# Zero products for TensorE inside the waits of the first and last steps

**Profiler page.** One profiled execution on the slowest core, in us unless ns is written; L12 is line 12 of the kernel. 1 busy time (PEld: TensorE's weight loads), 2 busy tenths in 40 slices (PEclk: granted clock), 3 DMA queues, 4 the chain that ended last, 5 costly groups with the idle time before them and its releaser, 6 DMA issues.

```text
span 784.4 us, 26749 instructions
## 1 busy us (share of the span) xinstructions
PE 714.3 (91%) x10848; PEld 583.3 (74%) x10848; DVE 540.8 (69%) x1282; ACT 548.0 (70%) x975; POOL 572.2 (73%) x857
## 2 busy tenths in 40 slices
PE   3579899999999999999999999999999999889765
PEld 2367677788788888787888878788788788678554
DVE  5566886777778777777778777777867767456332
ACT  2274777777787786877787786877787685876432
POOL 2468798969777777969777777969778795877320
PEclk9688999999999999999999999999999999999997
DMA  4000101010010101010100101010100101010000
GB/s 147 14 13 18 25 20 16 3 36 10 28 17 16 29 14 30 3 36 9 30 16 15 30 12 31 3 35 10 29 16 2 29 3 29 3 25 7 15 15 14
DMA packets 55611, 16.67 MB, mean 21 GB/s; under 512 B 37696, under 2 KB 54976, under 8 KB 55488
## 3 DMA queue, kind: packets, MB, share of 16 engines
q1 hardware_dynamic: 55488, 14.95, 8.3%
HBM read 6.54 MB, written 4.19 MB: 14 GB/s over the span
## 4 chain that ended last, share of the span: by engine, by line
PE 79%; DVE 9%; ACT 8%; issue 2%; DMA 0%; POOL 0%; SPq 0%; DVEq 0%; ACTq 0%; POOLq 0%
PE D L746 11%; PE D L675 9%; PE bx L774 8%; PE bx L802 8%; PE D L843 8%; PE D L677 7%; PE D L676 6%; PE bo L814 6%; PE D L730 4%; DVE nm L958 3%; PE bx L711 3%; ACT L665 2%; PE bx L797 2%; PE D L828 2%; ACT act L665 2%
## 5 line engine op out<-in xcount | busy, mean ns | idle before, releaser
L958 DVE TENSOR_REDUCE nm<-bx 128x8 f32<-128x512 f32 (+4 forms) x160 | 146.3, 964 | 61.1 <-PE bx L717 50.2
L555 POOL TENSOR_TENSOR psum<-psum,pT 128x368 f32<-128x368 f32 (+1 forms) x192 | 162.9, 848 | 7.5
L648 ACT ACTIVATE pT<-bx 128x1872 f32<-128x1872 f32 x64 | 111.8, 1747 | 21.0 <-PE bx L717 13.7
L746 PE MATMUL D<-wdown,act 128*128 128x128 f32 x768 | 92.8, 278 | 3.4 <-DVE act L917 3.3
L746 PEld LDWEIGHTS D<-wdown,act 128*128 128x128 f32 x768 | 89.0, 192 | 8.4 <-DVE th L910 2.9
L910 DVE SCALAR_TENSOR_TENSOR th<-th,D 128x512 f32<-128x512 f32 x96 | 64.8, 684 | 43.6 <-ACT th L631 43.3
L557 POOL TENSOR_TENSOR psum<-pT 128x128 f32<-128x128 f32 (+2 forms) x160 | 88.3, 569 | 0.0
L631 ACT ACTIVATE th<-D 128x512 f32<-128x512 f32 x96 | 55.8, 592 | 40.2 <-PE D L677 36.3
L917 DVE TENSOR_TENSOR act<-th,D 128x512 f32<-128x512 f32 x96 | 64.6, 683 | 24.6 <-PE D L677 24.1
L774 PE MATMUL bx<-kT,qblk 32*128 32x156 f32 (+3 forms) x2048 | 78.8, 292 | 2.5 <-DVE nm L958 2.5
L774 PEld LDWEIGHTS bx<-kT,qblk 32*128 32x128 f32 x2048 | 69.9, 190 | 9.8 <-issue 5.2
(11 more groups left out here) (141 smaller groups left out, 1692.0 us busy)
## 6 DMA issues: line engine op xcount, KB each, us to landing
x_in<-in_x SPq DMA_DIRECT2D x16, 256.0 KB, 2.9
vblk<-vn SPq DMA_DIRECT2D x256, 16.0 KB, 1.9
out_y<-x SPq DMA_DIRECT2D x16, 256.0 KB, 2.3
w<-in_w SPq DMA_DIRECT2D x2, 256.0 KB, 5.6
bconst<-in_bconst SPq DMA_DIRECT2D x1, 414.0 KB, 4.3
fconst<-in_fconst SPq DMA_DIRECT2D x1, 276.0 KB, 4.0
gate_i<-in_w_gate SPq DMA_DIRECT2D x1, 192.0 KB, 2.9
up_i<-in_w_up SPq DMA_DIRECT2D x1, 192.0 KB, 3.3
```

The lines of the kernel that those rows point to most:

```text
L555: pool.tensor_tensor(to, to, p[0], ALU.add).then_inc(acc_done.sem, 1)
L648: sc.activation(pT[w][:, :, at:at + wide], bxv[:, :, 0:wide], ACT.Exp, scale=HD ** -0.5).then_inc(exp_done.sem, 1)
L746: mm = pe.matmul(to[:, t * D:(t + 1) * D], act[SIDE[w]][:, n, t * P:(t + 1) * P], wdown[:, n], start=(n == 0), stop=(n == CH - 1))
L958: ins = ve.tensor_reduce(nm[w][:, run[0]:run[-1] + 1].rearrange("p b g -> p g b"), bxv[:, :, at:at + wide * len(run)].rearrange("p g (b c) ...
```

**Starting point.**

| what | value |
|---|---|
| time, median of 3 | 785.0 us |
| the profiled execution: its own time | 786.17 us |
| its span | 784.4 us |
| TensorE (PE) busy | 714.3 us, 91% of the span |
| VectorE, ScalarE, GpSimd busy | 540.8, 548.0, 572.2 us |
| share of the chain that ended last | PE 79%, DVE 9%, ACT 8%, issue 2% |
| mean granted TensorE clock | 0.973 of full speed |

**Computes.**

```python
x = x + 0.5 * ffn(layernorm(x), w_gate, w_up, w_down)
x = x + attn_block(layernorm(x), norm1, norm2, wq, wk, wv, wo, w1, b1, w2, b2, ls1, ls2)
x = x + 0.5 * ffn(layernorm(x), w_gate, w_up, w_down)

def ffn(x, w_gate, w_up, w_down):          # int weights times 1/127, hidden 384
    return (silu(x @ w_gate.T) * (x @ w_up.T)) @ w_down.T

def attn_block(x, ...):                    # 16 heads of 8, causal window of 125
    h = layernorm(x) * norm1_w + norm1_b
    Q, K, V = rope(h @ wq.T), rope(h @ wk.T), h @ wv.T
    x = x + (softmax(Q @ K.T / sqrt(8) + mask) @ V) @ wo.T * ls1
    h2 = layernorm(x) * norm2_w + norm2_b
    return x + (gelu(h2 @ w1.T + b1) @ w2.T + b2) * ls2
```

**Modification.** A new part "warm" in TensorE's list issues n products of a 128x128 tile of zeros with 128x512 zeros (bfloat16). For pair 0 they go into bank bo, for a later pair into the first bank of bx once that pair's last exp has read it; neither holds anything that is still wanted. GpSimd sets the zeros first. There are 10 such parts with 96 products: 14, 4, 2, 20, 10, 9, 5 in PE_FIRST, 8, 20, 4 in PE_LAST. TensorE's wait for the first weights moves from its start to its first transpose.

```diff
--- before.py
+++ after.py
@@ -75,11 +75,14 @@
 
 STEPS_GIVEN = 5
 PE_FIRST = (
-    (0, "lnT", "ffn1"), (0, "gate", "ffn1", 0), (0, "gate", "ffn1", 1), (0, "up", "ffn1", 0), (0, "gate", "ffn1", 2),
-    (0, "up", "ffn1", 1), (0, "up", "ffn1", 2), (0, "down", "ffn1"), (0, "lnT", "attn"), (0, "qk", 0), (1, "lnT", "ffn1"),
+    (0, "warm", 14), (0, "lnT", "ffn1"), (0, "warm", 4), (0, "gate", "ffn1", 0), (0, "gate", "ffn1", 1),
+    (0, "up", "ffn1", 0), (0, "gate", "ffn1", 2),
+    (0, "up", "ffn1", 1), (0, "up", "ffn1", 2), (0, "warm", 2), (0, "down", "ffn1"), (0, "warm", 20),
+    (0, "lnT", "attn"), (0, "warm", 10), (0, "qk", 0), (1, "lnT", "ffn1"),
     (0, "qk", 1), (1, "gate", "ffn1", 0), (1, "gate", "ffn1", 1), (1, "up", "ffn1", 0), (1, "gate", "ffn1", 2),
     (1, "up", "ffn1", 1), (1, "up", "ffn1", 2), (0, "max", 0, 0), (1, "down", "ffn1"), (0, "v"), (0, "max", 0, 1),
-    (0, "max", 1, 0), (1, "lnT", "attn"), (0, "max", 1, 1), (0, "nmT", 0), (1, "qk", 0), (0, "main", 0, 0), (1, "qk", 1),
+    (0, "warm", 9), (0, "max", 1, 0), (1, "lnT", "attn"), (0, "warm", 5), (0, "max", 1, 1), (0, "nmT", 0),
+    (1, "qk", 0), (0, "main", 0, 0), (1, "qk", 1),
     (2, "lnT", "ffn1"), (0, "nmT", 1), (0, "main", 0, 1), (2, "gate", "ffn1", 0), (2, "gate", "ffn1", 1),
     (2, "gate", "ffn1", 2), (2, "up", "ffn1", 0), (0, "main", 1, 0), (2, "up", "ffn1", 1), (2, "up", "ffn1", 2),
     (0, "main", 1, 1), (2, "down", "ffn1"), (1, "max", 0, 0), (0, "pv", 0), (1, "v"), (1, "max", 0, 1), (2, "lnT", "attn"),
@@ -121,10 +124,12 @@
     (1, "main", 0, 1), (1, "nmT", 1), (2, "pv", 1), (1, "main", 1, 0), (3, "lnT", "ffn2"), (2, "wo"), (3, "up", "ffn2", 0),
     (3, "gate", "ffn2", 0), (3, "gate", "ffn2", 1), (1, "main", 1, 1), (3, "up", "ffn2", 1), (3, "up", "ffn2", 2),
     (3, "gate", "ffn2", 2), (2, "lnT", "gelu"), (1, "pv", 0), (3, "down", "ffn2"), (2, "w1", 0), (2, "w1", 1), (2, "w1", 2),
-    (2, "w1", 3), (2, "w2"), (1, "pv", 1), (1, "wo"), (2, "lnT", "ffn2"), (2, "gate", "ffn2", 0), (2, "gate", "ffn2", 1),
+    (2, "w1", 3), (2, "w2"), (1, "pv", 1), (1, "warm", 8), (1, "wo"), (2, "lnT", "ffn2"),
+    (2, "gate", "ffn2", 0), (2, "gate", "ffn2", 1),
     (2, "up", "ffn2", 0), (2, "gate", "ffn2", 2), (2, "up", "ffn2", 1), (2, "up", "ffn2", 2), (1, "lnT", "gelu"),
-    (2, "down", "ffn2"), (1, "w1", 0), (1, "w1", 1), (1, "w1", 2), (1, "w1", 3), (1, "w2"), (1, "lnT", "ffn2"),
-    (1, "gate", "ffn2", 0), (1, "gate", "ffn2", 1), (1, "up", "ffn2", 0), (1, "gate", "ffn2", 2), (1, "up", "ffn2", 1),
+    (2, "down", "ffn2"), (1, "w1", 0), (1, "w1", 1), (1, "w1", 2), (1, "w1", 3), (1, "w2"), (1, "warm", 20), (1, "lnT", "ffn2"),
+    (1, "warm", 4), (1, "gate", "ffn2", 0), (1, "gate", "ffn2", 1), (1, "up", "ffn2", 0),
+    (1, "gate", "ffn2", 2), (1, "up", "ffn2", 1),
     (1, "up", "ffn2", 2), (1, "down", "ffn2"),
 )
 VE_FIRST = (
@@ -280,6 +285,8 @@
     user, before = {}, {}
     for pair, *part in program(PE_FIRST, PE_ORDER, PE_LAST):
         part = tuple(part)
+        if part[0] == "warm":
+            continue
         before[pair, part] = user.get(BANK[part])
         user[BANK[part]] = part, pair
     return before
@@ -337,6 +344,7 @@
         b2l = sb("b2l", [P, D])
         mhalf = sb("mhalf", [P, NT])
         warm = sb("warm", [P, NT])
+        zeros = sb("zeros", [P, 512], BF16)
         wgate = two("wgate", [P, HID], F32R)
         wup = two("wup", [P, HID], F32R)
         wqk2 = two("wqk", [P, 2 * D], F32R)
@@ -397,6 +405,7 @@
         down_ready, w1_ready, wqk_ready = count("down_ready"), count("w1_ready"), count("wqk_ready")
         norm1_ready, rest_ready = count("norm1_ready"), count("rest_ready")
         mhalf_set = count("mhalf_set")
+        zeros_set = count("zeros_set")
         vblk_set = [count(f"vblk_set_{n}") for n in range(2)]
         nparts_set = [count(f"nparts_set_{n}") for n in range(2)]
         x_loaded = count("x_loaded", 16)
@@ -496,6 +505,7 @@
 
         @block.gpsimd
         def _(pool):
+            pool.memset(zeros[:], 0.0).then_inc(zeros_set.sem, 1)
             for b in LN:
                 for n in range(2):
                     pool.memset(mv[b][n][:, :, 2], EPS_TWICE if b == "attn" else EPS).then_inc(eps_set.sem, 1)
@@ -668,8 +678,6 @@
 
         @block.tensor
         def _(pe):
-            pe.wait_ge(ffn_loaded.sem, 16 * len(FFN_LOADS))
-
             def three_products(to, still, moving):
 
                 pe.matmul(to, still[0], moving[0], start=True, stop=False)
@@ -722,8 +730,21 @@
                 return slice(BLK * g, BLK * g + BLK)
 
             def part(i, par, name, w=None, c=None):
+                if name == "warm":
+
+                    if i == 0:
+                        pe.wait_ge(zeros_set.sem, 1)
+                        to = bo[:]
+                    else:
+                        pe.wait_ge(exp_done.sem, exp_done.of(i))
+                        to = bx[:, 0:512]
+                    for _ in range(w):
+                        pe.matmul(to, zeros[:, 0:P], zeros[:], start=True, stop=True)
+                    return
                 pe.wait_ge(*bank_free(i, tuple(z for z in (name, w, c) if z is not None)))
                 if name == "lnT":
+                    if i == 0:
+                        pe.wait_ge(ffn_loaded.sem, 16 * len(FFN_LOADS))
                     pe.wait_ge(xn_done[w].sem, xn_done[w].of(i))
                     to = bd[BANK[name, w]]
                     for t in range(NT):
```

**Predicted.** TensorE was taken to bound most of the kernel, standing in chains with other engines in the first and last steps. About 7 us at the start, together with the end about 10, less 1.5, gave 776.5 us, range 773.5 to 780.5.

**Outcome.** The edit saved 1.1% of the run time.

The changed kernel takes 775.75 us, median of 4 runs (774.9 to 776.71), against 785.0 us before (782.41 to 785.17, 4 runs). The ratio is 0.9889 with a 95% interval of 0.9871 to 0.9908, so 7 to 10 us are saved. The profiled execution took 775.59 us itself, with a span of 773.8 us and a mean granted clock of 0.995 (before 0.973).

What follows compares the result with a forecast made beforehand.

Steps and rivals of the forecast that it cites:

- The products cost nothing: Zero products at about 0.23 us each fit TensorE's idle gaps, 20 of them taking 4.6 us in a gap of 5.77.
- The feared way to a slower kernel: Zeros fail to hold the clock, 20 take 8.6 us, twice, others overrun: some 7 us more, 792 us; chance of slower 0.03.
- The step that the clock stays high over the rest of each gap: After the zeros in each gap, the clock was expected to stay high until the gap ends, so the zeros cost nothing.
- the first gate and up: At the kernel's start, the first gate and up products on the chain were to get 0.9 us shorter.
- a transpose: At the kernel's start, a transpose on the chain was to get 0.4 us shorter.
- two max parts: At the kernel's start, the two late max parts on the chain were to get 1.8 us shorter.
- main: At the start, main and its neighbours were to get 1.2 us shorter, where exp then binds.
- The q, k and gate term: At the start, q and k save 1.4 us, the gates behind them 1.2, then bound by tanh and its product.
- wo and its transpose: At the end, wo (2.04 us for eight, where the same eight took 1.13 at 712.6) with its transpose saves 1.3 us.
- the last long gap: Behind the gap at 765 us, transpose and gate products save 2.2 us, until tanh and VectorE's products bind.
- a start won early stays won: TensorE bounds the middle, so the about 7 us won at the start last to the kernel's end.
- The deduction of 1.5 us: Taken off the gain for gaps where the clock falls anyway and for waits that move to VectorE and exp.

**Why the prediction was right, and which of its steps were not.**

The forecast was 776.5 us with 773.5 to 780.5; 775.75 us was measured.

**The main cause.** TensorE's granted clock fell to its lower level, 1.2 GHz, behind the gaps of the first and last steps, and real products there took almost twice as long (0.43 us apart instead of 0.23); zero products in the gaps keep it at 2.4 GHz. Between 28 and 39 us and between 54 and 66 us the granted clock was 0.50 before; from 20 to 66 us it is 1.00 after. With only one zero product in each of the ten places, all waits being the same, the kernel took 783.01 us, beside 784.38 before (median of 19 runs) and 775.75 with all 96: it is the filling of the gaps that counts.

**The products cost nothing: right.** The forecast took 0.23 us for a zero product, the price of a 512-column product at the high clock, and so fitted 20 into a gap of 5.77 us. They took 4.48 us in gaps of 5.8 and 5.7 us and left 1.5 and 1.4 us free. The feared way to a slower kernel, zeros that do not hold the clock so that 20 run for 8.6 us, did not occur. Only those of the first two parts ran slowly, in part or all (14 in 5.27 us, then 4 in 1.91). The 14 run while the first transposes wait for the layer norm; the 4 run while VectorE prepares the first gate's input, which it finishes at 11.45 us, and the gate starts at 11.60. The step that the clock stays high over the rest of each gap missed at the first: in the profiled execution it fell in the 2.36 us behind the 14.

**The sizes at the start.** The forecast was about 7 us: 0.9 for the first gate and up, 0.4 for a transpose, 2.6 for q, k and the gates behind them, 1.8 for two max parts, 1.2 for main. The starts of the same work in both traces show 0.63 for the first, 0.45 for the second, 1.95 for the third, 1.97 and 1.59 for the last two, in sum 6.59. Of the first, 0.39 us is hidden by first transposes that came later (8.94 us against 8.55); a second trace of the unchanged kernel has them at 8.86. The q, k and gate term was too large, because VectorE's rotation and tanh chain take over: the idle time ahead of the second q and k product grew from 0.65 to 1.07 us, and ahead of the up product behind the gates from 0.34 to 0.79.

**The sizes at the end.** Forecast 1.3 us for wo and its transpose and 2.2 behind the last long gap; the two traces show 1.34 and 2.22. With the zeros of the end alone the kernel took 780.76 us, 3.6 less than before.

**The step that failed: "a start won early stays won".** The middle carries it, from 5.46 us at 100 us to 5.48 at 667 us. But 1.1 of the 6.6 us that were won by 67 us was gone by 100 us: between 84 and 87 us the clock is at 0.50 after the change, and 64 pv products take 3.28 us instead of 1.89. With the zeros of the start alone the kernel took 779.85 us, 4.5 less than before, where about 7 had been forecast for the start. The rest of the forecast's excess lay in the one trace that it was read from, as the next paragraph has it. No zeros stand in the gaps ahead of 84 us (0.71, 0.33 and 1.56 us). A low stretch at this piece of work, between 82 and 92 us, stood in all four of the traces that had zero products in the short gaps at 47 to 53 us, and in none of the four others. Why it goes with them is open.

**The deduction of 1.5 us had the wrong reason.** It was meant for gaps where the clock falls anyway and for waits that move. The low stretch at 84 us is of that kind, 1.1 us. What was overlooked is that the profile of before was of an execution with 786.17 us, itself above its median of 785.0, and held a low stretch of its own at 674 to 678 us that cost 1.6 us. A second profile of the same kernel, at 783.52 us, does not have it. It also has the clock back before 64 us, where the first has it back after 66. Set beside it, the changed kernel is 4.4 us ahead at the start of the last pair's wo, and 3.5 us more at the last down: 4.4 for the start and 3.5 for the end, as the kernels with half of the zeros have it. So the low stretches of the first profiled execution were longer than those of the second, and the forecast took their length for the kernel's. Its terms add up to 10.4 us, rounded to about 10, the two first traces differ by 10.6 us in span, and the medians by 9.25, or by 8.6 from the median of 19 runs. That a deduction of 1.5 us for another reason brought the forecast to 8.5 us, so near to this, was luck.

**Which fillings count.** Without the first 14 products the kernel took 775.78 us beside 775.75: no worth shows in the medians, though in one trace (775.66 us, without the 9 and 5) the clock stayed high behind them and the first up product started at 13.21 us instead of 14.36. Without the 9 and 5 in the short gaps it took 777.23 us (775.66 to 777.8), and the clock fell behind 2.66 us of idle time although it had been high until then.

**What to carry to other kernels.**

Where a chain with other engines leaves TensorE idle, read the granted clock of the stretches behind the gaps and the spacing of equal products there (0.43 against 0.23 us here): that, not the idle time itself, is what filling a gap can win, and it is won only where the products are on the chain. Fill each gap up to a little short of its end, with products whose cost at the high clock fits it, and test each filling alone by leaving it out: where the work that it speeds up waits for another engine next, it may win nothing, as the first 14 did in the medians here. Before taking a size from one or two traces, compare each profiled execution's own time with its median, profile the kernel again where it differs, and follow the same milestones through the middle, which shows differences that the change did not bring.

**What the runs showed of the hardware.**

The time at which the clock comes back is not fixed. In the unchanged kernel it came back between 63 and 64 us in one execution and between 66 and 67 in another. Its times spread from 782.15 to 786.87 us over 19 runs, and they go with the mean granted clock: 0.978 or 0.979 in the three fastest, 0.971 in the two slowest. The Trainium skill, "TensorE: Matmul & The Clock Gate", Part 1, says that the activity window runs freely, independent of the kernel's start, and that the point of change therefore differs from run to run. The two profiles of the unchanged kernel agree with it. That the whole spread of 4.7 us comes from several gaps that each draw their own time is argued and not shown.

Whether the clock falls behind a gap of this size is not fixed either. Behind the same 14 products and 2.36, 2.41 and 2.34 us of idle time it fell in one trace of three: the four transposes that follow took 1.07, 0.63 and 0.63 us. Behind 2.66 us of idle time at 45.6 to 48.3 us it fell after more than 30 us at 1.00.

The granted clock of a profile's first microseconds is not to be trusted by itself. Before the change it reads 1.00 from 10 to 15 us, yet the gate products started 0.43 us apart there; the spacing of products decides.

```profile
10.00:15.00 5.00, 3.11 (x7) 2.03 (x8) 2.47 (x6) 1.25 (x3) 0.00 (x0) 1.00 0.38 129
...
12.69 0.63 PE L677 MATMUL D<-hT_ffn,wgate 128*128 128x512 f32 x1
13.12 0.63 PE L675 MATMUL D<-hT_ffn,wgate 128*128 128x512 f32 x1
```

Products of zeros hold the clock up. With 20 of them (4.48 us), into a bank that nobody reads, and 1.46 us of idle time behind them, the four transposes that follow take 0.63 us; without them, behind 5.77 us of idle time, they took 1.09.
